# Cross-attention's probability x value product one unit after its transposes, memory probabilities through a score bank, and both heads' rows normalised on GpSimd

**Profile.** One profiled execution on the slowest core, in us unless ns is written; L12 is line 12 of the kernel. 1 busy time (PEld: TensorE's weight loads), 2 busy tenths in 40 slices (PEclk: granted clock), 3 DMA queues, 4 the chain that ended last, 5 costly groups with the idle time before them and its releaser, 6 DMA issues.

```text
span 646.3 us, 13799 instructions
## 1 busy us (share of the span) xinstructions
PE 560.4 (87%) x5051; PEld 432.7 (67%) x5051; DVE 406.0 (63%) x1177; ACT 279.1 (43%) x776; POOL 211.5 (33%) x350
## 2 busy tenths in 40 slices
PE   5899998989998989877898998899788998889983
PEld 3676666767766666556776776778666777778641
DVE  4344554454565655568677777774777777776456
ACT  1323233333333344334555555554455555555242
POOL 4344455465455545413111212111211212111124
PEclk9778888898888899987999999999999999999997
DMA  4100000000000000000000000000000000000001
GB/s 132 40 2 2 1 1 1 2 1 2 1 2 1 1 1 18 1 1 17 9 11 17 16 16 18 13 7 17 18 1 18 17 16 16 2 2 2 1 0 33
DMA packets 15753, 7.69 MB, mean 12 GB/s; under 512 B 2305, under 2 KB 15698, under 8 KB 15698
## 3 DMA queue, kind: packets, MB, share of 16 engines
q1 hardware_dynamic: 14898, 6.68, 3.8%
q10 hardware_dynamic: 800, 0.27, 0.2%
HBM read 6.41 MB, written 0.53 MB: 11 GB/s over the span
## 4 chain that ended last, share of the span: by engine, by line
PE 64%; DVE 18%; ACT 9%; issue 6%; POOL 1%; DMA 1%; DVEq 0%; ACTq 0%; POOLq 0%; SPq 0%
PE bank L587 15%; PE bank L664 9%; PE bank L947 8%; PE bank L671 6%; PE bank L775 5%; PE bank L707 4%; DVE stat_b L1142 4%; PE bank L944 4%; PE bank L640 3%; DVE probT_b L1235 2%; ACT prob_a L468 2%; ACT prob_b L484 2%; DVE stat_a L1074 2%; ACT probT_b L439 1%; PE bank L976 1%
## 5 line engine op out<-in xcount | busy, mean ns | idle before, releaser
L344 POOL TENSOR_SCALAR prob_b<-prob_b,stat_b 128x544 f32<-128x544 f32 x64 | 45.9, 718 | 243.2 <-DVE stat_b L1148 243.2
L468 ACT ACTIVATE prob_a<-bank,stat_a 128x488 f32<-128x488 f32 (+42 forms) x128 | 60.3, 474 | 131.9 <-DVE stat_a L1074 131.9
L484 ACT ACTIVATE prob_b<-bank,stat_b 128x544 f32<-128x544 f32 x128 | 90.4, 711 | 34.5 <-DVE stat_b L1142 33.5
L363 POOL TENSOR_SCALAR prob_a<-prob_a,stat_a 128x488 f32<-128x488 f32 (+42 forms) x128 | 60.8, 481 | 130.6 <-DVE stat_a L1079 130.6
L1142 DVE TENSOR_REDUCE stat_b<-bank 128x1 f32<-128x544 f32 x128 | 91.5, 715 | 11.5 <-PE bank L775 11.0
L1074 DVE TENSOR_REDUCE stat_a<-bank 128x1 f32<-128x488 f32 (+42 forms) x128 | 50.8, 420 | 69.5 <-PE bank L674 69.2
L439 ACT ACTIVATE probT_b<-bank 128x512 f32<-128x512 f32 x64 | 38.2, 597 | 106.4 <-PE bank L587 106.4
L587 PE MATMUL bank<-ident,prob_b 128*128 128x128 f32 (+1 forms) x576 | 81.4, 283 | 0.0
L947 PE MATMUL bank<-probT_b,v_pair 128*64 128x128 f32 x1024 | 70.7, 281 | 0.0
L587 PEld LDWEIGHTS bank<-ident,prob_b 128*128 128x128 f32 (+1 forms) x576 | 61.7, 140 | 12.9 <-issue 5.9
L587 PE MATMUL bank<-ident,prob_a 128*128 128x128 f32 (+3 forms) x320 | 63.1, 332 | 1.2 <-POOL prob_a L363 1.2
(11 more groups left out here) (178 smaller groups left out, 1148.3 us busy)
## 6 DMA issues: line engine op xcount, KB each, us to landing
w_pair<-in_L_xattn_Wkv SPq DMA_DIRECT2D x32, 64.0 KB, 1.9
w_pair<-in_L_xattn_Wq SPq DMA_DIRECT2D x16, 64.0 KB, 1.9
w_pair<-in_L_xattn_Wm SPq DMA_DIRECT2D x16, 64.0 KB, 1.9
xwo_sb<-in_L_xattn_Wo SPq DMA_DIRECT2D x1, 512.0 KB
we_sb<-in_L_ffn_W SPq DMA_DIRECT2D x1, 512.0 KB
out_x<-prob_a SPq DMA_DIRECT2D x2, 256.0 KB, 2.5
x_sb<-in_x SPq DMA_DIRECT2D x1, 256.0 KB, 3.6
x_sb<-in_x ACTq DMA_DIRECT2D x1, 256.0 KB, 4.0
```

What stands on the lines that cost most here:

```text
L344: pool.tensor_scalar(row, row, stat_b[:, 2, 0:1], 1.0, ALU.mult, ALU.mult).then_inc(g_nb, 1)
L363: pool.tensor_scalar(row, row, stat_a[:, 2, gg % 2, t:t + 1], 1.0, ALU.mult, ALU.mult).then_inc(g_na, 1)
L468: act.activation(prob_a[gg % 2][:, t, 0:n], bank[:, t, 0:n], ACT.Exp, bias=stat_a[:, 0, gg % 2, t:t + 1], scale=1.0, accum_out=stat_a[:, 1 ...
L484: act.activation(prob_b[i][:, h, :].rearrange("p (c n) -> p c n", c=2), bank[:, 2 * h:2 * h + 2, 0:KH], ACT.Exp, bias=stat_b[:, 0, h:h + 1 ...
```

**Timings so far.**

- time, median of 3 (lowest to highest): 649.95 us (646.73 to 650.46)
- the profiled execution, its span: 648.77 us, 646.3 us
- busy: PE, DVE, ACT, POOL: 560.4, 406.0, 279.1, 211.5 us
- granted TensorE clock, whole span: 0.928 of full speed
- 400 to 500 us: busy PE, DVE, ACT, POOL: 88.75, 71.46, 50.04, 18.07 us
- the same 100 us: granted clock: 1.00
- products of cross-attention, first to last: 286.4 to 606.6 us
- one copy of a transposed head on DVE, on ACT; of the memories: 0.68, 0.60; 0.27 us
- one unit that waits for memory pieces, from its scores to the next (423.71 to 429.68); the next two (to 434.14, 438.49): 5.97; 4.46, 4.35 us
- on PE from start to what follows: a Q or K piece, a V piece (two halves), a memory piece; a product: 0.87, 1.06, 0.68; 1.29 us
- the copies and subtractions of one memory piece on DVE: 0.40 + 0.46 + 0.41 us, 1.3 us with handovers
- one scaling of a head's row on DVE, on POOL: 0.50, 0.72 us

**Reference program.**

```python
xn = layernorm(x) * ln_g + ln_b
q = split_heads(xn @ Wq)
kv = xn @ Wkv
k, v = split_heads(kv[..., :INNER]), split_heads(kv[..., INNER:])
mem = split_heads(memories @ Wm)
k = concatenate([k, mem], axis=2)
v = concatenate([v, mem], axis=2)
attn = softmax(einsum('bhid,bhjd->bhij', q, k) * DIM_HEAD ** -0.5)
out = einsum('bhij,bhjd->bhid', attn, v) @ Wo + bo
```

**Change tried.** The product of unit u is issued in unit u + 1, after that unit's transposes and projection piece. The transposed token probabilities get two sets of tiles, in space that self-attention's transposed probabilities held; the transposed memory probabilities get two tiles as well. The memory transposes go to free columns of score bank 2, before the other transposes, and VectorE takes the second maximum only after them; the second exponential waits for their copy. GpSimd scales the rows of both heads. The V projection is one piece instead of two, the pieces move by one unit, and the memory piece goes through bank 7 after the product.

```diff
+TM_BANK, TM_COLS = 2, slice(KH, KH + P)
...
-        probT_b = [sb(f"probT_b{h}", [P, T, P]) for h in range(2)]
-        probTm = sb("probTm", [2 * M, P])
+        probT_b = [[probT_a[:, 2 * i + h, :].rearrange("p (c n) -> p c n", n=P) for h in range(2)] for i in range(2)]
+        probTm = [sb(f"probTm{i}", [2 * M, P]) for i in range(2)]
...
             def normalise(u, i):
 
-                pool.wait_ge(v_rcb, u * 2 + 1)
-                stand_alone(pool, "pool")
-                row = prob_b[i][:, 0, :]
-                pool.tensor_scalar(row, row, stat_b[:, 2, 0:1], 1.0, ALU.mult,
-                                   ALU.mult).then_inc(g_nb, 1)
+                for h in range(2):
+                    pool.wait_ge(v_rcb, u * 2 + h + 1)
+                    stand_alone(pool, "pool")
+                    row = prob_b[i][:, h, :]
+                    pool.tensor_scalar(row, row, stat_b[:, 2, h:h + 1], 1.0, ALU.mult,
+                                       ALU.mult).then_inc(g_nb, 1)
...
+            def out_copy(u, p, it):
+
+                act.wait_ge(pe_pvb, u + 1)
+                copy(outT_b[:, bass.ds(p, 1), it * P:(it + 1) * P], bank[:, 6, 0:P].unsqueeze(1), a_ob)
+
             def unit(pg, k, it, slot=None):
 
                 u = pg * 4 + it
-                last = slot == NB * NU - 1
-                act.wait_ge(pe_trb, u * 2 + 2)
-                copy(probT_b[1][:], bank[:, 5, :].rearrange("p (c n) -> p c n", n=P), a_evb)
-                if not last:
+                if slot != NB * NU - 1:
                     exp_b(u + 1, 0, 1 - it % 2)
+                    act.wait_ge(v_evm, u + 1)
                     exp_b(u + 1, 1, 1 - it % 2)
                 if slot == 3:
                     xn_evac(1)
-                act.wait_ge(pe_pvb, u + 1)
-                p = slot // T % NP if slot is not None else pg - pg_row[0]
-                copy(outT_b[:, bass.ds(p, 1), it * P:(it + 1) * P], bank[:, 6, 0:P].unsqueeze(1), a_ob)
-                if it in (0, 2) and (slot is None or slot < NB * NU - T):
-                    piece(pg + 1, 1 - k, (K, None, V)[it])
-                if it == 3 and (slot is None or slot < NB * NU - 2 * T):
+                if it in (1, 2) and (slot is None or slot < NB * NU - T):
+                    piece(pg + 1, 1 - k, (None, K, V)[it])
+                if it == 3 and slot != 3 and (slot is None or slot < NB * NU - 2 * T):
+                    piece(pg + 2, k, Q)
+                act.wait_ge(pe_trb, u * 2 + 2)
+                copy(probT_b[it % 2][1], bank[:, 5, :].rearrange("p (c n) -> p c n", n=P), a_evb)
+                if slot != 0:
+                    if slot is None:
+                        out_copy(pg * 4 + it - 1, pg - pg_row[0] if it else pg - (pg_row[0] + 1), (it - 1) % T)
+                    else:
+                        out_copy(u - 1, (slot - 1) // T % NP, (it - 1) % T)
+                if slot == 3:
                     piece(pg + 2, k, Q)
...
-            def piece(pg, k, row, j, n=7, tiles=range(T)):
+            def piece(pg, k, row, j, n=7):
 
                 first = isinstance(pg, int) and pg == 0
                 if j == MEM:
+                    pe.wait_ge(a_pj, pg * A_PJ + A_Q)
+                    pe.wait_ge(v_pj, pg * V_PJ + V_Q)
...
                 if j == K:
                     pe.wait_ge(a_pj, pg * A_PJ + A_Q)
-                    pe.wait_ge(v_pj, pg * V_PJ + V_Q)
+                    pe.wait_ge(v_pj, pg * V_PJ + V_MEM)
                     project(pg, k, row, 1, n)
                 if j == V:
-                    if tiles[0] == 0:
-                        pe.wait_ge(a_pj, pg * A_PJ + A_K)
-                        pe.wait_ge(v_pj, pg * V_PJ + V_PJ)
-                    for t in tiles:
+                    pe.wait_ge(a_pj, pg * A_PJ + A_K)
+                    pe.wait_ge(v_pj, pg * V_PJ + V_PJ)
+                    for t in range(T):
                         last = pe.matmul(bank[:, n, t * P:(t + 1) * P], xnT[row][:, t * P:(t + 1) * P],
                                          w_pair[k][:, 2, :], start=True, stop=True)
-                    if tiles[-1] == T - 1:
-                        last.then_inc(pe_pj, 1)
+                    last.then_inc(pe_pj, 1)
 
             def scores_b(pg, k, it, u=None):
 
                 if u is not None:
                     pe.wait_ge(a_expb, u * 2 + 2)
+                    if not isinstance(u, int) or u > 0:
+                        pe.wait_ge(v_evm, u)
                 if it == 0:
                     pe.wait_ge(v_pj, pg * V_PJ + V_PJ)
...
+            def transposes_mem(u, it):
+
+                pe.wait_ge(g_nb, u * 2 + 2)
+                stand_alone(pe, "pe")
+                transpose_to(bank[0:2 * M, TM_BANK, TM_COLS],
+                             prob_b[it % 2][:].rearrange("p h n -> p (h n)")[:, S:S + 2 * M]).then_inc(pe_trm, 1)
+
+            def transposes_b(it, h):
+
+                for c in range(T):
+                    last = transpose_to(bank[:, 4 + h, c * P:(c + 1) * P], prob_b[it % 2][:, h, TOKENS[h].start + c * P:TOKENS[h].start + (c + 1) * P])
+                last.then_inc(pe_trb, 1)
+
+            def pv_b(pg, k, it):
+
+                u = pg * 4 + it
+                pe.wait_ge(v_evb, u + 1)
+                pe.wait_ge(v_evm, u + 1)
+                pe.wait_ge(a_evb, u + 1)
+                if not isinstance(u, int) or u > 0:
+                    pe.wait_ge(a_ob, u)
+                if it == 0:
+                    pe.wait_ge(a_pj, pg * A_PJ + A_PJ)
+                pe.matmul(bank[:, 6, 0:P], vm_pair[k][:], probTm[it % 2][:], start=True, stop=False, skip_group_check=True)
+                for c in range(T):
+                    for h in range(2):
+                        last = pe.matmul(bank[OWN[h], 6, 0:P], v_pair[k][:, c, OWN[h]], probT_b[it % 2][h][:, c, :],
+                                         start=False, stop=(c == T - 1), tile_position=(0, XD * h), skip_group_check=True)
+                last.then_inc(pe_pvb, 1)
+
             def unit(pg, k, row, it, slot=None):
 
                 u = pg * 4 + it
+                projects = slot is None or slot < NB * NU - T
+
+                def ahead(n):
+
+                    return row if slot is None else (slot + n * T) // NU
 
                 if it < T - 1:
                     scores_b(pg, k, it + 1, u)
                 elif slot != NB * NU - 1:
                     scores_b(pg + 1, 1 - k, 0, u)
+                transposes_mem(u, it)
+                if slot == 0:
+                    evacuated(NB * NTR - 2)
+                    evacuated(NB * NTR - 1)
                 for h in range(2):
-                    if slot == 0 and h == 0:
-                        evacuated(NB * NTR - 2)
-                        evacuated(NB * NTR - 1)
-                        pe.wait_ge(v_oa, 2 * NB * G)
-                    pe.wait_ge((g_nb, v_nb)[h], u + 1)
-                    if h == 1 and slot != 0:
-                        pe.wait_ge(a_ob, u)
-                    stand_alone(pe, "pe")
-                    for c in range(T):
-                        last = transpose_to(bank[:, 4 + h, c * P:(c + 1) * P], prob_b[it % 2][:, h, TOKENS[h].start + c * P:TOKENS[h].start + (c + 1) * P])
-                    if h == 1 and it == 0 and (slot is None or slot < NB * NU - T):
-                        piece(pg + 1, 1 - k, (slot + T) // NU if slot is not None else row, MEM, 6)
-                    if h == 1:
-                        last = transpose_to(bank[0:2 * M, 6, P:2 * P], prob_b[it % 2][:].rearrange("p h n -> p (h n)")[:, S:S + 2 * M])
-                    last.then_inc(pe_trb, 1)
...
+                    if slot != 0:
+                        pe.wait_ge((v_evb, a_evb)[h], u)
+                    transposes_b(it, h)
                 if slot == 0:
...
+                    pe.wait_ge(v_oa, 2 * NB * G)
+                    pe.wait_ge(a_pj, A_PJ + A_Q)
+                    pe.wait_ge(v_pj, V_PJ + V_Q)
+                    wo_a(1)
...
+                if projects and it in (1, 2) and slot != NU + 1:
+                    piece(pg + 1, 1 - k, ahead(1), (None, K, V)[it])
+                if it == T - 1 and slot != 3 and (slot is None or slot < NB * NU - 2 * T):
+                    piece(pg + 2, k, ahead(2), Q)
+                if not projects:
                     if it == 0:
                         pe.wait_ge(a_pj, NB * NP * A_PJ)
...
+                        wo_b(range(NP - 2), (0, ))
+                    else:
+                        if it == 1:
+                            pe.wait_ge(a_ob, u - 1)
+                            wo_b((NP - 2, ), (0, ))
+                        wo_b(range(NP - 1), (it, ))
+                if it:
+                    pv_b(pg, k, it - 1)
+                elif slot != 0:
+                    pv_b(pg - 1, 1 - k, T - 1)
+                if projects and it == 0:
+                    if slot == 0:
+                        pe.wait_ge(v_za, 2)
+                    piece(pg + 1, 1 - k, ahead(1), MEM)
                 if slot == 3:
```

(66 more changed lines are left out.)

**After the run.** The kernel now needs 5.5% less time.

| | median (lowest to highest) | ratio to before, 95% interval |
|---|---|---|
| before | 649.45 us (646.73 to 650.46) | |
| changed | 614.17 us (613.43 to 624.88) | 0.945 (0.941 to 0.949) |
| changed, measured again | 612.12 us (609.13 to 616.04), before there 648.37 | 0.944 (0.938 to 0.949) |

The change takes off 35 us, 5.5%; 614 was predicted. The profiled execution of the first, 624.88 us, was a disturbed one (mean granted clock 0.905 against 0.924 to 0.928 in the others) and isn't read.

The account below looks back on a forecast made before the run. The prediction took TensorE and its waits as the bound; 42 us gained over 16 pairs, less some 6 us kept by first and last units, layer-norm work and small stalls, gave 650 - 36 = 614 us, range 602 to 633.

Parts of the forecast that it names:

- The wait before the product is the gain: TensorE's idle time before the probability x value product, 0.57 us a unit between 400 and 500 us, goes with the delay.
- TensorE's own work is 16.3 us a head pair (four units), against 19.2: Cross-attention units: 3.2 us each plus 3.5 us of projections a pair make 16.3 us, against about 19.2 before.
- 2.6 and 42: Gain in cross-attention: at best 2.6 us a head pair, 42 us over 16 pairs.
- a delay of a maximum: The memory piece's 1.3 us on VectorE delays the following maximum by about 0.5 us, mostly covered.
- 6 us off for the first and last units and small stalls: Deduction from the 42 us: first and last units, layer-norm work and small stalls keep some 6 us.
- The other engines can follow: In each unit the other engines allow the next scores at 3.7 us, while TensorE is free at 4.1 on average.
- GpSimd's second row hides: GpSimd's scaling of the second head's row, 0.72 us, hides behind the next scores.
- The ring could be the longer one: Slower case: chain across engines of about 4.5 us, 5.25 a unit with projection pieces, 666 us; slower had chance 0.05.

**Why the prediction was right.**

The main cause of the gain: before, TensorE waited before at least 48 of the 64 probability x value products of cross-attention for copies of the same unit's data or of the memory piece, 34.0 us in all; after, 0.5 us. From the first scores to the last product cross-attention shrank from 332.9 to 297.0 us, and the kernel from 649 to 614 us. TensorE's idle time in that stretch fell from 38.6 to 10.1 us, 28.4 of the 35.9: about the 33.5 us before the products, less the waits before scores (for the second exponential) and before transposes (for GpSimd's row), which rose from 0.8 and nothing to 4.2 and 1.2. The other 7.5 us lie in its busy time, for the same matmuls, and aren't assigned as a whole. The V projection, now one piece, went from 18.3 to 15.8 us busy; and from 290 to 310 us the granted clock was 0.83 before and 1.00 after, which by an estimate from these two numbers is at most 20 x 0.17 = 3.4 us. From 400 to 570 us it was 1.00 in both.

- **"The wait before the product is the gain", right.** Four profiled executions stand on it, with the wait before the products and the time: before 34.0 us and 648.8; with only the memory piece moved out of the product's way 30.4 and 646.0; with the product delayed but the memories' transposes left in its bank 18.8 and 633.6; changed 0.5 and 616.0. The steps are 3.6, 11.6 and 18.3 us of wait, and 2.7, 12.4 and 17.6 us of time.
- **"TensorE's own work is 16.3 us a head pair (four units), against 19.2", too low by 0.7.** A pair takes 16.96 us in the trace. The mis-sized term is the product: 1.3 us was forecast, and from its start to the next scores it takes 1.44 (507.86 to 509.30), 0.6 us a pair. This could be read before: the table of the kernel before has 1.29, but in its timeline a product takes 1.41 (437.08 to 438.49). So the gain in the units is 16 x (19.2 - 16.96) = 36 us. The sum that led to 614 holds two more slips. 19.2 less 16.3 makes 2.9 us a pair and 46 us, where the prediction went on with 2.6 and 42; the difference isn't worked out there, only set beside a delay of a maximum that cost TensorE nothing. And it took 6 us off for the first and last units and small stalls, while cross-attention as a whole gained 35.9 us, no less than the 16 pairs make. The two deductions, 10 us together, are as large as what the pairs fell short: the mechanism was right, and that the sum met 614.17 us so closely was luck.
- **"The other engines can follow", right.** With the scaling of the second head's row given back to VectorE the changed kernel took 616.0 us, ratio to before 0.951 (0.945 to 0.957) against 0.945 (0.941 to 0.949), so no difference clear of the noise; VectorE was then busy for 79.7 of 100 us. The memory piece does delay the next first maximum, as forecast: it starts 1.47 us after the scores (506.59 against 505.12) where 1.06 was the rule, and TensorE, busy with a projection, loses nothing.
- **"GpSimd's second row hides", right.** It isn't a gain either: in the kernel before it alone measured 652.1 us against 648.7 (ratio 1.005, 1.0005 to 1.009).
- **"The ring could be the longer one" (exponential, reciprocal, GpSimd, memory transpose, second maximum, memory copy and the next exponential; 666 us) did not come about.** The four units of a pair take 4.16 to 4.43 us and not 5.25, and TensorE's waits at the two places where the ring would show, for the second exponential and for GpSimd's row, are 5.4 us in all. With the product back in its own unit, and the new order kept, the kernel did become slower than before, 687.9 us, but by another path: TensorE waited 51.3 us before its products, for head 0's copy, which now stands behind two maxima on VectorE, and its clock fell at times.
- **What the prediction passed over:** it treated the memories' move to a score bank as a cost only. With the delay and VectorE's scaling, but the memories' transposes in bank 6 beside the product, the product still waits for the current unit's memory copy: 638.3 us, 10 under the kernel before. The same kernel with them in the score bank, and the order of copies that goes with it, takes 616.0. Bank and order together are thus the larger part of the gain; how much either is alone was not tried. The Trainium skill, page "PSUM — Partial Sum Buffer", section "PSUM bank collisions raise a hardware error", says that two engines must not be in one bank on the same partitions at the same time, even at other columns, and wants the bank guarded by semaphores. No run here took that guard away, so no run shows the collision; the runs show what the guard cost with this order of copies, 18.8 us of waits against 0.5.

**What to carry to other kernels.**

When a product waits for copies of what the same engine has just transposed, move the product one unit back and give the copies a second buffer; expect about the idle time before it (here 33.5 us of it went, and 35 us of time). Then look at which PSUM bank the delayed product writes: if a copy of the current unit reads that bank, a wait stays, with no data behind it (18.8 us here, with that copy behind a longer one). And taking away the wait that ends last shows the one behind it (here 14.6 us became 14.0 us more of another), so add up the whole ring before you price one.

**What the runs showed of the hardware.**

From 400 to 500 us TensorE's granted clock was 1.00 in both kernels, with the engine busy for 88.75 us before and for 99.01 us after, so more work in less time cost no clock here. With the product back in its own unit it fell: TensorE was busy for 3.05 and 2.94 of 4 us in two stretches in a row (488 to 496 us), and in the next two the granted clock was 0.70 and then 0.50, the lower of its two levels (1.2 GHz), though it was then busy for 3.40 and 4.00 us. The Trainium skill, page "TensorE: Matmul & The Clock Gate", section "What's actually happening", describes a gate that passes half the pulses after too little activity; the trace agrees, with the 0.50 above. I had not expected it from waits of 0.8 us a unit (51.3 us over 64 units): it adds to the 688 us of that kernel, and how much of it was not measured apart.
